# A switch between an attention stage and an expert stage: work moved out of it into the blocks before and behind it

## The edit

VectorE's last choice pieces (all but the first five of tile 0) leave the switch: `late` runs one to three of them at the end of each of the first 14 expert blocks, and the table is transposed and stored inside block 14. The tables' scales are worked out beside the last output projection of the attention stage. The raw up table is loaded at the start, its maximum is taken in the first eight attention blocks, and ScalarE scales an eighth of it in each of the last eight. Six of the down table's 16 turns stand ahead of the first expert block, the others between its chunks. The one-hot buffers go from four to three: unit 3 reuses buffer 0, its build moves from pieces 0, 2, 4 and 6 to pieces 4, 8, 9 and 10, and in the first block units 1 and 2 are built behind pieces 1 and 5. The sum is written over `yb`, so that tile's next load waits for the store. VectorE's loop over expert blocks is written out. `choose` moves out unchanged but for its parameters.

```diff
-                    for t, table in enumerate((expert_down, expert_up)):
-                        sp.dma_start(share[:, t], table.rearrange("(p c) d -> p (c d)", c=LO)[
-                            :, bass.ds(i * (LO * D // NI), LO * D // NI)]).then_inc(d_rows, 16)
+                    sp.dma_start(share[:], table.rearrange("(p c) d -> p (c d)", c=LO)[
+                        :, bass.ds((i - i0) * (2 * LO * D // NI), 2 * LO * D // NI)]).then_inc(d_rows, 16)
...
-                        sp.dma_start(rows[:], expert_up.rearrange("(p c) d -> p (c d)", c=LO)).then_inc(d_up, 16)
...
+                sp.dma_start(rows[:], expert_up.rearrange("(p c) d -> p (c d)", c=LO)).then_inc(d_up, 16)
...
-                for w in range(W):
-                    sp.wait_ge(aux_dve, NI * ND + w + 2)
-                    sp.dma_start(tab_scratch[W * NI + w], tabT[:, w].rearrange("p a q -> p (a q)")).then_inc(st_tab[w], 16)
...
+                        part = rows[:, bass.ds((i - NI // 2) * (2 * LO * D // NI), 2 * LO * D // NI)]
+                        act.activation(part, part, ACT.Copy, scale=up_s[:]).then_inc(up_scaled, 1)
...
+                    dve.tensor_reduce(out=up_col[:, 0:1], in_=am[:, 0:NI // 2], axis=AX.X, op=ALU.max).then_inc(up_step, 1)
+                    dve.wait_ge(up_step, 1)
...
+                                      op0=ALU.mult).then_inc(up_ready, 1)
 
...
-                own = choose(W * (NI - 1), 0)
-                body(NI - 1, False, own[:5])
-                for m in range(2):
-                    oT_lo(ptb[:], 4 * NI - 1 + m, m, late_lo)
-                    for piece in own[5 + 2 * m:7 + 2 * m]:
-                        piece()
-                for piece in own[9:13]:
-                    piece()
+                body(0, True, choose(dve, 0, 0)[:2])
...
+                body(NI - 1, False, own[:2])
+
+                dve.wait_ge(a_max, NI)
+                for n in range(2):
...
+                oT_lo(ptb[:], 4 * NI - 1, 0, late_lo)
+                dve.wait_ge(x_row, 1)
+                dve.tensor_reduce(out=xtop[:], in_=sim[0][0:3, 0, 0:P], axis=AX.X, op=ALU.max).then_inc(x_top, 1)
+                dve.wait_ge(x_top, 1)
+                dve.tensor_scalar(out=xdiag[:], in0=ident[0:3, 0:3], scalar1=xtop[:], scalar2=None,
+                                  op0=ALU.mult).then_inc(x_top, 1)
+                oT_lo(ptb[:], 4 * NI, 1, late_lo)
...
                 dve.wait_ge(aux_full, NU * NI + 1)
                 add_x(NI, 1, aux[0], False)
-                dve.wait_ge(tab_ready, W * NI + 1)
-                dve.memset(spare[:], 0.0)
-                for piece in choose(W * NI - 1, 1):
+                for piece in own[2:5]:
                     piece()
-                for w in range(W):
...
                     body(i, False)
 
-                for m in range(2):
-                    late_o(NI, m)
+                late_o(NI, 0)
+                pe.wait_ge(x_col, 3)
+                pe.transpose(sim[0][0:3, 0, 0:P], xcol[:], ident[:]).then_inc(x_row, 1)
+                late_o(NI, 1)
...
                 pe.wait_ge(late_lo, 2 * NI)
                 project(aux[0])
-                wait_emptied(pe, NI - 1, USES[NU - 1][0])
...
+            AHEAD = 6
+            GROUPS = [0, 4, 1, 2, 5, 3, 6, 7]
...
-            left = [sb(f"left{n}", [P, UQ, P], BF16)[:] for n in range(2)] + [unit[:, n].bitcast(BF16) for n in range(2)]
+            left = [sb("left0", [P, UQ, P], BF16)[:]] + [unit[:, n].bitcast(BF16) for n in range(2)]
...
+                    for w in range(W):
+                        if not first:
+                            store(i - 1, w)
+                            sp.wait_ge(st_out[w], 16 * i)
+                        load_y(i, w)
...
+                for w in range(W):
+                    sp.wait_ge(x_out, w + 1)
+                    sp.dma_start(tab_scratch[W * NI + w], tabT[:, w].rearrange("p a q -> p (a q)")).then_inc(st_tab[w], 16)
...
-                for m in range(ND2):
-                    chunk = rows[:, 2 * D * m:2 * D * (m + 1)]
-                    pool.tensor_scalar(out=chunk, in0=chunk, scalar1=up_s[:], scalar2=None,
-                                       op0=ALU.mult).then_inc(up_scaled, 1)
...
-                act.wait_ge(x_scale, 4)
-                for u in range(NT):
...
+                for u in range(AHEAD):
+                    down_high(u)
+
                 def body(i, first):
                     for m in range(ND2):
+                        if first and m % 2 == 0:
+                            for u in range(m + AHEAD, min(m + AHEAD + 2, NT)):
+                                down_high(u)
...
-                            act.wait_ge(up_scaled, m + 1)
                             act.activation(upw_h[:, 2 * m:2 * m + 2].rearrange("p c d -> p (c d)"),
                                            rows[:, 2 * D * m:2 * D * (m + 1)], ACT.Copy).then_inc(up_hi, 1)
...
-                        if first:
-                            if u >= 2:
+                        if u == 3:
+                            dve.wait_ge(c_done, NP * i + 4)
+                        elif first:
+                            if u >= 1:
                                 dve.wait_ge(up_lo, ND2)
+                        elif u == 0:
+                            dve.wait_ge(c_done, NP * i)
                         else:
                             dve.wait_ge(c_done, NP * i - NP + 4 * u + 4)
-                        dve.tensor_tensor(out=left[u].rearrange("p q (c d) -> p q c d", d=2),
+                        dve.tensor_tensor(out=left[u % 3].rearrange("p q (c d) -> p q c d", d=2),
...
-                        dve.wait_ge(x_undo, 2)
+                    dve.wait_ge(x_undo, 2 if i < NI - 1 else 3)
-                    dve.scalar_tensor_tensor(out=res[:, w], in0=ups[w][:, 0:D], scalar=unscale[:, bass.ds(W * i + w, 1)],
+                    dve.scalar_tensor_tensor(out=yb[:, w], in0=ups[w][:, 0:D], scalar=unscale[:, bass.ds(W * i + w, 1)],
                                              in1=yb[:, w], op0=ALU.mult, op1=ALU.add).then_inc(add_done[w], 1)
+
+                t0, t1 = choose(dve, W * NI - W, 0), choose(dve, W * NI - W + 1, 1)
+                late = [t0[5:6], t0[6:7], t0[7:8], t0[8:10], t0[10:12], t0[12:13] + t1[0:1], t1[1:3], t1[3:4], t1[4:5],
+                        t1[5:6], t1[6:8], t1[8:10], t1[10:12], t1[12:13]]
+
...
                 def body(i, first):
                     prepare(i, first)
-                    early_units = 2 if first else 3
+                    low_parts = {}
+                    if first:
+                        for u in range(AHEAD, NT):
+                            low_parts.setdefault((u - AHEAD) // 3, []).append(lambda u=u: down_low(u))
+                    for u in range(1 if first else 3):
+                        for m, step in enumerate(build(i, u, first)):
+                            for low_part in low_parts.get(4 * u + m, []):
+                                low_part()
                             step()
+                        if i == NI - 2 and u == 0:
+                            table_rows()
                     steps = {}
-                    for u in range(early_units, NUN):
-                        for m, step in enumerate(build(i, u, first)):
-                            steps[2 * m if not first else 4 * u - 7 + m] = step
+                    if first:
+                        steps = {1: build(i, 1, True), 5: build(i, 2, True)}
+                    left_rows, onehot_rows, right_0, right_1 = build(i, 3, first)
+                    steps.update({4: [left_rows], 8: [onehot_rows], 9: [right_0], 10: [right_1]})
                     for n in range(NP):
                         if n == 8:
                             low(i, 7, first)
                         times_c(i, n)
-                        if n in steps:
-                            steps[n]()
+                        for step in steps.get(n, []):
+                            step()
                         if n > 0 and n != 8:
                             low(i, n - 1, first)
                         if n == 9 and not first:
-                            finish(i - 1, 1, isinstance(i, int) and i == 1)
+                            finish(i - 1, 1, i == 1)
                     low(i, NP - 1, first)
                     finish(i, 0, first)
-
-                body(0, True)
-                body(1, False)
-                with dve.Fori(2, NI) as i:
-                    body(i, False)
+                    for piece in late[i] if i < len(late) else []:
+                        piece()
+                for i in range(NI):
+                    body(i, i == 0)
...
-                for u in range(2, NT):
+                for u in range(AHEAD):
                     down_turn(u)
...
+                        if first and m % 2 == 0:
+                            for u in range(m + AHEAD, min(m + AHEAD + 2, NT)):
+                                down_turn(u)
```

(266 more changed lines are left out.)

264 lines of the change are left out of this document (55 added, 209 removed).

## What the kernel has to compute

```python
x  = L0_attn_x                        # 2 x 2048 tokens, 256 wide, f32
xn = layernorm(x)
# attention: 16 heads of 64, windows of 128 tokens, 16 extra key and value rows per head
a  = softmax(mask(q @ k.T) / 8) @ v   # q, k, v = split(rmsnorm(xn) * gamma @ w_qkv)
# product-key experts: 8 heads, 64 x 64 = 4096 experts, 8 chosen per head
s1, i1 = top_k(sim1, 8); s2, i2 = top_k(sim2, 8)
fs, pk = top_k(s1[:, None] + s2[None], 8)
fi     = (i1[:, None] * 64 + i2[None])[pk]
h      = gelu(xr @ expert_down[fi].T) * relu(fs)   # xr = rmsnorm(xn) * norm_w
out    = x + a @ w_out + h @ expert_up[fi]
```

## Where the time went without the edit

| what | value |
| --- | --- |
| median of 3 runs | 1778.33 us (1777.8 to 1780.54) |
| the profiled execution: its time, its span | 1779.38 us, 1777.7 us |
| busy over the span | PE 94%, DVE 83%, ACT 48%, POOL 7% |
| a stretch of attention, 790 to 838 us | PE 47.38 of 48.00, DVE 40.40, ACT 29.19 |
| the switch, 886 to 900 us | PE 6.60 of 14.00, DVE 13.49, clock 0.76 |
| 900 to 910 us | PE 0.00 of 10.00, DVE 9.23, clock 0.53 |
| 910 to 920 us | PE 4.94 of 10.00, DVE 4.86, clock 0.50 |
| 920 to 950 us | PE 29.71 of 30.00, ACT 27.35, POOL 29.92 |
| 950 to 970 us | PE 2.40 of 20.00, DVE 2.38, POOL 19.00 |
| 970 to 990 us | PE 8.20 of 20.00, DVE 19.96, clock 0.50 |
| a stretch of the expert stage, 1100 to 1152 us | PE 50.80 of 52.00, DVE 45.59, clock 1.00 |
| VectorE's build of one unit there, mean of each operation | 2.29 us (`left`), 0.69 us (`onehot`), 1.22 us twice (`right`) |

### Profiler output for the unedited kernel

How to read it: one execution, slowest core, us unless ns; L and a number is a source line. 1 busy time by engine, 2 the same in 40 slices (tenths; PEclk the granted TensorE clock), 3 DMA queues, 4 the chain that set the end, 5 groups by cost and what they waited for, 6 DMA issues and landing times. The chain is left out here.

```text
span 1777.7 us, 45921 instructions
## 1 busy us (share of the span) xinstructions
PE 1673.9 (94%) x16962; PEld 1411.5 (79%) x16962; DVE 1474.2 (83%) x4646; ACT 851.8 (48%) x2126; POOL 123.5 (7%) x240
## 2 busy tenths in 40 slices
PE   6999999999999999999954899999999999999999
PEld 5677787777777777778644788888988888889888
DVE  5588888888888888888885888888889888888896
ACT  2755556555555665555534333444444334444442
POOL 1000000000000000000038000000000000000000
PEclk9999999999999999999967899999999999999999
DMA  6011110001110011111400000000000000000000
GB/s 194 7 38 40 38 40 31 19 32 40 40 38 31 19 34 38 40 38 40 194 27 11 8 24 24 16 22 6 22 22 22 22 22 16 22 6 22 22 22 12
DMA packets 47253, 60.41 MB, mean 34 GB/s; under 512 B 5744, under 2 KB 38512, under 8 KB 46704
## 3 DMA queue, kind: packets, MB, share of 16 engines
q1 hardware_dynamic: 47216, 59.92, 10.3%
HBM read 43.98 MB, written 15.93 MB: 34 GB/s over the span
## 5 line engine op out<-in xcount | busy, mean ns | idle before, releaser
L1388 ACT ACTIVATE tok_h<-early 128x512 f16<-128x512 f32 x256 | 161.3, 630 | 307.4 <-DVE early L1512 306.9
L301 PE MATMUL ups<-upw_h,tok_l 128*128 128x256 f16 x1024 | 280.5, 274 | 21.0 <-DVE tok_l L1520 21.0
L302 PE MATMUL ups<-upw_l,tok_h 128*128 128x256 f16 x1024 | 280.3, 274 | 0.0
L303 PE MATMUL ups<-upw_h,tok_h 128*128 128x256 f16 x1024 | 280.2, 274 | 0.0
L303 PE MATMUL dps<-zb,wd_h 128*128 128x256 f16 x1024 | 279.1, 273 | 0.0
L302 PE MATMUL dps<-zb,wd_h 128*128 128x256 f16 x1024 | 279.1, 273 | 0.0
L301 PE MATMUL dps<-zb,wd_l 128*128 128x256 f16 x1024 | 279.1, 273 | 0.0
L1377 ACT ACTIVATE early<-dps,undo_d 128x512 f32<-128x512 f32 x256 | 175.8, 687 | 179.9 <-PE dps L303 178.5
L1512 DVE SCALAR_TENSOR_TENSOR early<-cps,g_s,early 128x512 f32<-128x512 f32 x256 | 189.9, 747 | 80.3 <-ACT early L1377 49.0
L523 ACT ACTIVATE prob<-sim,negmax 128x144 f32<-128x144 f32 x512 | 188.1, 392 | 26.0 <-DVE negmax L838 26.0
L1520 DVE TENSOR_TENSOR tok_l<-early,tok_h 128x512 f16<-128x512 f32 x256 | 175.1, 684 | 3.6
(11 more groups left out here) (216 smaller groups left out, 3745.9 us busy)
## 6 DMA issues: line engine op xcount, KB each, us to landing
xin<-in_L_attn_x SPq DMA_DIRECT2D x17, 256.0 KB, 3.6
z_scratch<-zhl SPq DMA_DIRECT2D x16, 256.0 KB, 2.0
share<-in_L_ffn_expert_down SPq DMA_DIRECT2D x16, 256.0 KB, 2.8
share<-in_L_ffn_expert_up SPq DMA_DIRECT2D x16, 256.0 KB, 3.0
xres<-in_L_attn_x SPq DMA_DIRECT2D x16, 256.0 KB, 2.7
out<-y SPq DMA_DIRECT2D x32, 128.0 KB, 1.7
early<-in_L_ffn_expert_down SPq DMA_DIRECT2D x1, 4096.0 KB, 12.7
rows<-in_L_ffn_expert_up SPq DMA_DIRECT2D x1, 4096.0 KB, 22.1
```

The lines of the kernel that those rows point to most:

```text
L301: pe.matmul(outp, wl, xh, start=first, stop=False)
L302: pe.matmul(outp, wh, xl, start=False, stop=False)
L303: return pe.matmul(outp, wh, xh, start=False, stop=last)
L1388: act.activation(tok_piece(tok_h, n), tok_piece(g, n), ACT.Copy).then_inc(tok_hi, 1)
```

## Forecast, written ahead of the run

It took the switch, where no engine works at full rate, and TensorE's wait for VectorE in each steady block as the time to win: 1778 - 29 - 14 = 1735 us, between 1722 and 1750.

## Timing with the edit

Change in run time: -2.7%.

The changed kernel takes 1730.28 us (median of 4 runs, 1729.41 to 1733.52) against 1778.13 us, a ratio of 0.9731 (95% interval 0.9715 to 0.9748): 47.85 us less. The two traces thus lie 45.9 us apart.

A forecast was written before the change was run, and what follows sets the result against it.

The forecast's parts named there:

- 29 us from the switch between the stages: Switch from attention to expert stage: up products were to start near 958 us instead of 986.96, giving 29 us.
- 14 us from the expert blocks: Steady expert blocks: a 1.2 us TensorE wait goes; 15 blocks give up to 18 us, 14 counted.
- The choice leaves the switch, and the down turns begin 18 us earlier.: Switch: two or three choice pieces of about 4 us remain; down turns start near 898 instead of 915.9, 18 us.
- The late pieces fit into VectorE's wait for ScalarE in the blocks.: Expert blocks: late choice pieces, at most 2 us per block, fit into VectorE's 2.9 us wait for ScalarE.
- The up table's second part, and not the scaling, follows close on the first block's down phase.: First block: down phase stays about 33 us, ends near 933, not 969; up table's second part 2 us behind.
- Eight pieces and two builds take about 24 us before the up products can begin.: First block: eight 1.3 us pieces, two units and one `left` take VectorE about 24 us, where it took 18.
- TensorE's wait of 1.2 us a block goes, worth 14 us over 15 blocks.: Steady blocks: moving three of unit 3's four operations behind piece 8 removes the wait; up to 18 us, 14 counted.
- Scaling in attention is free.: Attention stage: ScalarE's scaling of the up table falls into its idle time; no cost was counted.
- The danger that was named: Blocks: VectorE passes TensorE by 3 us in each of 15, giving back 45; near 1794 us; slower has chance 0.03.

## Afterwards

### Why the prediction was right

It forecast 1735 us, 29 us from the switch between the stages and 14 us from the expert blocks; measured were 1730.28 us and, in the traces, 33.3 and 12.6 us. The main cause of the gain is that two pieces of work were taken out of a serial switch. With GpSimd's scaling of the up table and the last two tiles' choice both put back, the kernel took 1762.86 us: they are worth 32.6 of the 47.85 us.

- *The choice leaves the switch, and the down turns begin 18 us earlier.* They began 17.4 us earlier. With the choice alone put back the kernel took 1749.28 us, 19.0 us more, and TensorE stood idle from 895 to 915 us while VectorE worked.
- *The late pieces fit into VectorE's wait for ScalarE in the blocks.* Shown: without them the blocks kept their period of 49.87 us, and only VectorE's wait grew: 3.3 us a block, where it was 0.9 to 2.8.
- *The up table's second part, and not the scaling, follows close on the first block's down phase.* The last gelu ended at 930.4 us and the first build behind the table began at 932.1, forecast near 933 and 935; it waited 0.3 us for the table. With the scaling alone put back on GpSimd the kernel took 1743.36 us, 13.1 us more, and that build began at 942.4.
- *Eight pieces and two builds take about 24 us before the up products can begin.* They took 21.7 us, from 932.13 to 953.83, where 17.9 us were needed before. The forecast counted all eight pieces in full, but the first half of VectorE's work on the first two pieces, 1.4 us, ran at 930.4, ahead of the builds. This term, with the 2.9 us by which the first build began sooner than forecast, is the mis-sized one: the up products began 33.1 us earlier instead of 29. The forecast's own terms are also loose by 1 to 2 us: 898 and 33 give 931, where it wrote 933, and 933, 2 and 24 give 959, where it wrote 958. The builds also show the price of going from four one-hot buffers to three, 3.8 us; that price was read from the traces and not tried by itself.
- *TensorE's wait of 1.2 us a block goes, worth 14 us over 15 blocks.* The period fell by 0.88 us, from 50.75 to 49.87, as a new wait of 0.3 us appeared ahead of piece 12, for the unit that is now built just in time. With the new place of unit 3 alone in the old kernel the time fell by 13.2 us, to 1765.31 us.
- *Scaling in attention is free.* A block of the attention stage takes 52.77 us with ScalarE's scaling, from one store of the split tokens to the next, and took 52.80 us before.

The runs close the account: 13.2 us for the place of unit 3 (1778.47 to 1765.31), 32.6 us for choice and scaling (1762.86 to 1730.28), and 2.4 us between them (1765.31 to 1762.86) for all the rest, together 48.2 us from 1778.47. The rest was not taken apart by runs. By the traces of the two kernels on either side of it, the scales' place beside the projection lets GpSimd's scaling begin 3.1 us earlier (916.4 instead of 919.5), the scaling runs 4.0 us shorter, and the longer builds take 3.8 us back: 3.3 us, against 2.4 by the medians.

The danger that was named, VectorE pushed past TensorE by the late pieces and the tighter build, did not come: VectorE still waited 0.9 to 2.8 us for ScalarE in each of twelve blocks, and TensorE was busy 51.69 of 52.00 us.

### What to carry to other kernels

Between two stages, follow the chain from the last busy TensorE instruction to the first of the next stage and price each link alone; links in series add up, and work that does not depend on the switch can go to an engine that waits in the steady state of either side. Where one engine builds operands for another piece by piece, look at which piece a build must precede: moving it from ahead of a boundary to just ahead of its use gave 0.88 us in each block here, for one changed line. A buffer given up can come back as a serial build in the first pass, here 3.8 us by the traces, even if the steady state does not notice: its period was 49.87 us with four buffers and with three.

### What was not expected of the hardware

GpSimd's scaling of the same table took 31.15 us before and 27.17 us when it was put back into the new order. Its instructions, by line and operation (ns min/median/max, first and last start), first in the kernel before, then with the scaling put back:

```profile
L1352 POOL TENSOR_SCALAR rows<-rows,up_s x16: 1557/1570/3902, 920.1 to 949.7; 128x512 f32<-128x512 f32 x16
```

```profile
L1408 POOL TENSOR_SCALAR rows<-rows,up_s x16: 1559/1566/2717, 897.4 to 923.0; 128x512 f32<-128x512 f32 x16
```

The median operation is the same; single ones are held up, one of them to 3.90 us. In the kernel before they are four operations that follow one another, 3.90, 2.70, 3.24 and 2.70 us, together 6.4 us longer than the others. They run just while VectorE builds units 0 and 1, as its timeline beside GpSimd's shows (935 to 947 us; five of GpSimd's operations stand in its line, the four and one of 1.56 us ahead of them):

```profile
934.10 14.05 POOL L1352 TENSOR_SCALAR rows<-rows,up_s 128x512 f32<-128x512 f32 x5
...
935.32 2.29 DVE L1478 TENSOR_TENSOR left<-ids,iota 128x4096 bf16<-128x4096 bf16 x1
...
944.15 2.65 DVE L1495 TENSOR_TENSOR right<-onehot,wpart 128x2048 f16<-128x2048 f16 x2
```

In the new order only unit 0 is built during the scaling, and the held-up operations add 2.4 us: the difference is the 4.0 us. Both times repeat: the scaling took 31.16 us in the old kernel with unit 3's place alone changed, and 27.18 us in the new one with choice and scaling both put back. VectorE pays too: of the four operations that write `wpart`, which take 352 ns by median in the changed kernel, some took up to 771 ns while GpSimd scaled in the kernel before, and up to 776 ns with the scaling put back. The Trainium skill, in "SBUF — State Buffer", section "SBUF: two separate sides", says that VectorE and GpSimd share a pair of ports as an exclusive lock, held for a whole instruction while the other blocks; on VectorE's side it names operations in a two-port mode and, against a GpSimd operation that reads SBUF, those with two inputs in SBUF. The stretched operations agree with that, as `left`, `onehot` and `right` each have two inputs there; no run here took the lock apart from other causes.

The same last projection of the attention stage ran at either of TensorE's two clock levels, 2.4 or 1.2 GHz, in kernels that are alike up to there or nearly so. First the changed kernel, then that with the scaling put back on GpSimd (granted clock in the third column from the end):

```profile
885.00:890.00 5.00, 2.66 (x14) 2.27 (x15) 3.44 (x19) 1.15 (x2) 0.00 (x0) 0.75 0.08 28
890.00:895.00 5.00, 4.01 (x19) 3.72 (x18) 0.97 (x4) 0.00 (x0) 0.00 (x0) 0.56 0.00 0
```

```profile
885.00:890.00 5.00, 2.57 (x19) 1.95 (x18) 3.28 (x17) 1.19 (x2) 0.00 (x0) 1.00 0.08 28
890.00:895.00 5.00, 2.24 (x19) 2.03 (x18) 3.33 (x25) 0.00 (x0) 0.00 (x0) 0.94 0.07 26
```

In the first the clock had fallen when the 24 products began at 888.55, and the last began at 893.60, 5.1 us later; in the second they took from 889.17 to 891.96, 2.8 us. From 885 us up to the first product TensorE had been busy 1.2 of 3.5 us in the first and 1.7 of 4.1 us in the second. With the choice alone put back, which changes nothing ahead of these products, they took 2.8 us as well (888.00 to 890.78). The four runs of the changed kernel lie 4.1 us apart, and the longest has the lowest mean granted clock, 0.987 against 0.991 in the shortest; only the longest has a trace, so where in the kernel they part is not shown. Terms of some 2 us are therefore taken from several runs and not from one trace.
